# Last matrix as the standing operand in the wide expert units, results turned by the vector engine

## The diff under test

In units of more than one tile (`turned_out`: 16 of the 17):

- `chunk_down` loads a 128 x 128 block of the last matrix as the standing operand and lets the gated product of all tiles move (512 or 384 columns), so that the result has features on the partitions. Before, a 128 x 128 block of the gated product stood and 256 columns of the matrix moved. There are 6 matmuls per slice, in place of 12 (4 tiles) or 9 (3 tiles); the number of moving columns is the same.
- Even units use banks 4 and 5, odd units banks 6 and 7. The first `chunk_down` of a routed unit (all but the first) waits for the result of the unit before the last one instead of the last one.
- `chunk_y` turns the two banks out by two transposes of 32 x 32 squares in place of two copies, and comes after the first split of the next job (`behind`) instead of before it.
- The store of a unit is 8 DMAs with pieces of 128 bytes, in place of one DMA with pieces of 1 KB; the waits on it are counted accordingly.

```diff
+def turned_out(i):
+    return routed(i) and tiles(i) > 1
+
+def stores(u):
+    return DC * P // SQ if turned_out(ROUTED + u) else 1
+
+def stored(b, end):
+    return 16 * sum(stores(v) for v in range(b, end, 2))
...
+        def unit_bank(i, c):
+            return bank[4 + 2 * ((i - ROUTED) % 2) + c]
...
                 sp.wait_ge(s_chunk_added, i + 1)
+                if turned_out(i):
+                    for k in range(P // SQ):
+                        rows_of = y_dram[slot * P:(slot + n) * P, :].rearrange("(s r) (c k f) -> k r c s f", r=SQ, c=DC, f=SQ)
+                        y = y_ring[u % 2][k * SQ:(k + 1) * SQ, 0:n * D].rearrange("r (c s f) -> r c s f", c=DC, f=SQ)
+                        for c in range(DC):
+                            sp.dma_start(rows_of[k, :, c], y[:, c]).then_inc(s_y_out[u % 2], 16)
+                    return
...
-                pool.wait_ge(s_y_out[b], 16 * sum(u % 2 == b for u in range(UNITS)))
+                pool.wait_ge(s_y_out[b], stored(b, UNITS))
...
-                    at_least(dve, s_y_out[u % 2], 16 * (u // 2))
+                    at_least(dve, s_y_out[u % 2], stored(u % 2, u))
...
+                if turned_out(i):
+                    for c in range(DC):
+                        added = dve.transpose(y_ring[u % 2][:, c * n * P:(c + 1) * n * P], unit_bank(i, c)[:, 0:n * P])
+                    added.then_inc(s_chunk_added, 1)
+                    return
...
-                    if m == 0 and i not in (0, HALF_2):
+                    if m == 0 and i not in (0, HALF_2) and not turned_out(i - 1):
                         chunk_y(i - 1)
...
             def behind(i, m):
+                if m == 0 and turned_out(i - 1):
+                    chunk_y(i - 1)
...
-                dve.wait_ge(s_y_out[0], 16 * (UNITS // 2 + 1))
+                dve.wait_ge(s_y_out[0], stored(0, UNITS))
...
                 if m == 0:
-                    at_least(pe, s_chunk_added, i)
+                    at_least(pe, s_chunk_added, i - 1 if routed(i) and i > ROUTED else i)
...
+                if turned_out(i):
+                    high, low = (x[m % 2][:, 0:n * P] for x in (gT_h, gT_l))
+                    for c in range(DC):
+                        at = last_at(m) + c * P
+                        w_h, w_l = into[:, at:at + P], into[:, at + WCOLS:at + WCOLS + P]
+                        for t, (w, a) in enumerate(((w_h, high), (w_l, high), (w_h, low))):
+                            mm = pe.matmul(unit_bank(i, c)[:, 0:n * P], w, a, start=(m == 0 and t == 0),
+                                           stop=(m == HC - 1 and t == 2), skip_group_check=True)
+                    mm.then_inc(s_chunk_down, 1)
+                    return
```

## The program it belongs to

```
def swiglu(x, w1, w3, w2): return silu(x @ w1.T) * (x @ w3.T) @ w2.T

x = x + adj @ (layernorm(x) @ weight) + bias
h = layernorm(x)
scores = softmax(h @ gate_w.T);  top 2 of 8 experts per row -> comb
y = sum over e of comb[:, e] * swiglu(h, w1[e], w3[e], w2[e])   # hidden size 768
x = x + y + swiglu(h, sw1, sw3, sw2)                            # hidden size 1536
```

## Where the time went without the edit

| | before |
|---|---|
| median of 3 runs | 983.58 us |
| the profiled execution, its own time | 984.13 us |
| its span in the trace | 982.2 us |
| TensorE matmul busy | 973.2 us (99%) |
| TensorE weight loads busy | 859.9 us (88%) |
| VectorE busy | 553.2 us (56%) |
| ScalarE busy | 373.3 us (38%) |
| GpSimd busy | 387.6 us (39%) |
| granted TensorE clock | 1.00 of full speed |
| DMA moved | 131.36 MB in 109240 packets, 66320 of them under 512 bytes |

### Profiler output for the unedited kernel

The page is one execution under the profiler, slowest core; times in us unless marked ns, Lnnn a source line. Parts: engine busy times, 40 slices in busy tenths (PEclk is TensorE's granted clock), DMA queues, the critical chain, the costliest instruction groups (busy, mean ns, idle before and its releaser), DMA issues.

```text
span 982.2 us, 14769 instructions
## 1 busy us (share of the span) xinstructions
PE 973.2 (99%) x5499; PEld 859.9 (88%) x5499; DVE 553.2 (56%) x1049; ACT 373.3 (38%) x600; POOL 387.6 (39%) x408
## 2 busy tenths in 40 slices
PE   9999999999999999999999999999999999999998
PEld 5888788788998888898989999898989998888888
DVE  6867666676557553454455445454555455555555
ACT  6743443434343433333333333333333343333332
POOL 1124334344307067707071634537071608523330
PEclk9999999999999999999999999999999999999999
DMA  9687877977631144332433535262433311322221
GB/s 336 197 241 236 267 240 233 273 236 231 208 113 65 33 140 160 115 65 65 91 119 71 168 82 185 71 184 90 92 92 72 107 37 45 92 65 65 65 63 41
DMA packets 109240, 131.36 MB, mean 134 GB/s; under 512 B 66320, under 2 KB 83984, under 8 KB 109168
## 3 DMA queue, kind: packets, MB, share of 16 engines
q1 hardware_dynamic: 98752, 99.60, 35.8%
q0 software_dynamic: 10416, 30.81, 8.8%
HBM read 92.11 MB, written 38.27 MB: 133 GB/s over the span
## 4 chain that ended last, share of the span: by engine, by line
PE 94%; DVE 2%; POOL 2%; issue 1%; ACT 1%; DMA 0%; POOLq 0%; DVEq 0%; ACTq 0%
PE bank L1417 45%; PE bank L1445 23%; PE bank L1324 21%; PE bank L1343 2%; PE bank L1317 2%; DVE adj_l L914 1%; POOL W L624 1%; PE bank L1359 1%; POOL gathered L700 1%; PE bank L1380 1%; DVE logit_hl L994 1%; POOL W L622 0%; PE bank L1373 0%; PE bank L1372 0%; DMA gathered<-y_dram,pos 0%
## 5 line engine op out<-in xcount | busy, mean ns | idle before, releaser
L1417 PE MATMUL bank<-xTc_h,W 128*128 128x512 f32 (+2 forms) x1488 | 455.9, 368 | 0.0
L1417 PEld LDWEIGHTS bank<-xTc_h,W 128*128 128x128 f32 x1488 | 275.5, 188 | 34.9
L1417 PE MATMUL bank<-xTc_l,W 128*128 128x512 f32 (+2 forms) x744 | 274.4, 369 | 0.0
L1191 DVE TENSOR_TENSOR g<-bank,sil 128x512 f32<-128x512 f32 (+2 forms) x186 | 116.5, 626 | 241.7 <-ACT sil L822 241.5
L1445 PE MATMUL bank<-W,gT_h 128*128 128x256 f32 x1302 | 243.4, 284 | 1.9 <-DVE gT_l L1204 1.8
L1445 PEld LDWEIGHTS bank<-W,gT_h 128*128 128x128 f32 x1302 | 210.6, 190 | 16.5 <-DVE gT_l L1204 6.7
L822 ACT ACTIVATE sil<-bank 128x512 f32<-128x512 f32 (+2 forms) x186 | 101.5, 546 | 323.6 <-PE bank L1417 323.5
L1324 PE MATMUL bank<-adj_h,xn_hl 128*128 128x512 f32 (+1 forms) x664 | 202.2, 380 | 2.2 <-DVE adj_l L914 2.0
L1445 PE MATMUL bank<-W,gT_l 128*128 128x256 f32 x651 | 183.9, 282 | 0.0
L1204 DVE TENSOR_TENSOR gT_l<-g,gT_h 128x512 fp32r<-128x512 f32 (+2 forms) x185 | 131.5, 711 | 82.0 <-ACT gT_h L828 82.0
L622 POOL TENSOR_SCALAR W<-raw_w 128x512 fp32r<-128x512 f32 x87 | 66.1, 760 | 254.3 <-PE bank L1445 221.3
(11 more groups left out here) (118 smaller groups left out, 578.3 us busy)
## 6 DMA issues: line engine op xcount, KB each, us to landing
adj_raw<-adj_in SPq DMA_DIRECT2D x65, 512.0 KB, 4.3
raw_w<-experts_in SPq DMA_DIRECT2D x30, 768.0 KB, 4.4
adj_raw<-adj_in SPq DMA_DIRECT2D x26, 384.0 KB, 4.5
sorted_dram<-zrow POOLq DMA_DIRECT2D x54, 128.0 KB, 4.2
sorted_dram<-zrow POOLq DMA_DIRECT2D x20, 256.0 KB, 4.7
xt<-sorted_dram SPq DMA_DIRECT2D x64, 64.0 KB, 2.3
y_dram<-y_ring SPq DMA_DIRECT2D x8, 512.0 KB, 3.3
xt<-sorted_dram SPq DMA_DIRECT2D x64, 48.0 KB, 4.2
```

What stands on the lines that cost most here:

```text
L1191: dve.tensor_tensor(g[b][:, 0:n * P], bank[2 * b + 1][:, 0:n * P], sil[b][:, 0:n * P], ALU.mult).then_inc(s_chunk_product, 1)
L1417: mm = pe.matmul(dst[:, 0:n * P], w, moving, start=(k == 0), stop=(k == 3 * DC - 1))
```

## Expected

The prediction took TensorE to bound the kernel throughout the routed units. Savings of 3.4 us (matmuls), 1.1 us (4-tile wait) and 0.3 us (small waits) made 4.8 us, so 978.8 us, range 977.0 to 981.4 us.

## On the chip

New time over old: 0.9966, so close to no change.

| | before | after |
|---|---|---|
| median | 983.64 us (6 runs, 983.35 to 984.30) | 980.14 us (6 runs, 979.72 to 980.78) |
| ratio to before | | 0.9966, 95% interval 0.9955 to 0.9977 |
| profiled execution, its own time and span | 984.13 us, 982.2 us | 980.78 us, 978.8 us |

The account below looks back on a forecast made before the run.

Parts of the forecast that it names:

- fewer matmuls for the same columns: `chunk_down` slices of 4-tile and 3-tile units: 0.04 us and 0.03 us saved in each of 48, about 3.4 us.
- the wait at the first `chunk_down` of a 4-tile unit: 0.15 us, put down to the split behind VectorE's copies; removal in 7 units saves about 1.1 us.
- The small waits in other units: Waits of the same kind in units other than those 7; their removal may give 0.3 us.
- What was said to be free: Transposes cost VectorE what the copies did; 128-byte stores cost a queue, no engine, with most of a unit to land.
- slow stores: Last wide unit's eight stores end about 9 us after gathers could begin; TensorE waits, about 988 us; called unlikely.

## Looking back

### Why the prediction was nearly right, and where it failed

**What made the kernel faster: fewer matmuls for the same columns.** The prediction took this from the distances of matmuls of different width: 0.04 us in each slice of a 4-tile unit and 0.03 us in each slice of a 3-tile unit, 3.4 us in all. The mechanism was right and the size nearly so: 3.2 us. The slices of `chunk_down` in these units took 121.4 us before, 121.2 us with only the old matmuls put back in the changed kernel, and 118.0 us after. An undisturbed slice went from 1.437 to 1.392 us with six matmuls fewer, and from 1.070 to 1.047 us with three fewer: both times about 7.5 ns for each matmul left out. That the matmuls carry the gain was shown by putting only the old ones back, with the new banks, the new order, the transposes and the stores kept (the rows of the result are then mixed): 983.11 us, beside 983.49 us of the kernel before and 980.14 us of the changed one. By that figure an estimate for a 4-tile slice, with six matmuls fewer, would be 0.015 us; the fp32r matmuls of this trace, at a granted clock of 1.00, show 0.045 us, and the measurement decides.

**The step that failed: the wait at the first `chunk_down` of a 4-tile unit.** The prediction put its 0.15 us down to the split of the gated product standing behind the copies of the last result, and took 1.1 us for its removal. The observation was right and the cause was wrong. The copies were moved behind the split and the wait stayed: about 1.55 us where the next slice took 1.39, in all 8 such units (the prediction counted 7; the first one, behind the shared expert, has it too). The cause is GpSimd. It starts to split the next weights when an expert's last `chunk_down` ends, and its subtraction (1.29 us, operands in SBUF) holds back the vector engine's split, which also reads two operands in SBUF: 1.65 us in place of 0.69. Before, the copies used up time in which the split would have been held back anyway. This was shown from both sides. With GpSimd's start one slice later the changed kernel took 979.19 us and the split 0.69 us; the same edit in the kernel before, with the copies still in front, took it from 983.49 to 982.23 us.

The chain named only TensorE there, and the prediction looked for the nearest extra work on the vector engine. The sign to read was the duration: one `gT_l` of 1.53 us among others of 0.69. A queue of copies makes an operation start late; it does not make it take twice its time. And the copies of 1.29 us that the prediction cited stand at the start of a 3-tile unit. There the split began 2.12 us after the gated product where 1.15 is usual, and that cost TensorE 0.02 us: `chunk_down` took 1.09 us for 1.07. At the start of the 4-tile unit, where TensorE lost 0.15 us, the copies take 1.01 us, and the split began 1.54 us after the gated product where 1.39 is usual; it did so too with GpSimd's later start, when no wait was left. The gated product (`g`) and the split at the 3-tile unit, in the kernel before and then in the changed kernel with the old matmuls put back, where the split goes first:

```profile
604.16 0.56 DVE L1191 TENSOR_TENSOR g<-bank,sil 128x384 f32<-128x384 f32 x1 [1.33 <-ACT sil L822]
606.28 0.55 DVE L1204 TENSOR_TENSOR gT_l<-g,gT_h 128x384 fp32r<-128x384 f32 x1
```

```profile
603.86 0.56 DVE L1223 TENSOR_TENSOR g<-bank,sil 128x384 f32<-128x384 f32 x1 [1.33 <-ACT sil L849]
605.01 0.56 DVE L1236 TENSOR_TENSOR gT_l<-g,gT_h 128x384 fp32r<-128x384 f32 x1 [0.59 <-ACT gT_h L855]
```

**The small waits in other units.** The prediction gave them 0.3 us. The unit of 1 tile gained 0.2 us: its second `chunk_up` took 1.29 us in place of 1.48, also with the old matmuls. The second `chunk_down` of the 8 units of 3 tiles gained another 0.2 us, also with the old matmuls (1.07 us for 1.09). Some 0.25 us more came from three units in which the kernel before had `chunk_up` of 2.12 and 2.13 us in place of 2.08; they are gone also with GpSimd's later start in the kernel before, and their cause is open. About as much as all this was lost in two places that the prediction did not have. In the changed kernel the first two `chunk_up` of every 3-tile unit take 2.12 us in place of 2.08, about 0.6 us in all, of which about 0.2 us came back in the `chunk_down` between them (1.36 us where the other 4-tile slices take 1.39). This loss came with the new matmuls: it is there with plain copies and one store in place of the transposes and the eight stores, and absent when the old matmuls are put back. Which property of them makes it was not tried. And the second job of the last shared half is 0.26 us longer; there TensorE waits for the first gathers, and one of them took 1.17 us for 0.94. The longer gather is there in all three kernels with the new matmuls (the changed one, the one with GpSimd's later start and the one with plain copies); its cause was not tried either.

**What was said to be free was free.** The prediction took the transposes to cost the vector engine what the copies did, and the stores to have time to land. Transposes of 512 columns out of PSUM took 0.71 us at most, where the copies took 0.69, and the stores landed as this line of the changed kernel's trace shows (the store's issues and their landing):

```profile
L572 SPq DMA_DIRECT2D y_dram<-y_ring x128: 316/486/1609, 473.2 to 803.0; - x128
DMA to landing us min/median/max: 1.7/2.0/3.4
```

The last of these issues begins at 803.0 us, so it landed by 807, and GpSimd gathers from 821.5 us on: slow stores, which the prediction named as the strongest way to a longer time (about 988 us), had some 14 us of room. With plain copies and one store in place of them the kernel took 980.50 us, not less than 980.14.

**The sum.** Forecast were 3.4 us by the matmuls, 1.1 us by the 4-tile wait and 0.3 us by small ones: 4.8 us, 978.8 us. The traces show 3.2 us, 0 us and about 0.65 us, and about 0.65 us lost again in the longer `chunk_up` (0.4 us over the wide units) and in the last shared half: 3.2 of the 3.4 us between the spans. The time was 980.14 us, and the range of 977.0 to 981.4 us held it. That the last two terms cancel is luck; the loss was not foreseen.

### What to carry to other kernels

Where TensorE is busy all the time, it can pay to put the operand with the longer free side in motion: the columns stay the same, and every matmul left out gave back some 7.5 ns here, 3.2 us for 432 of them. Before a wait is charged to the work queued in front of an operation, compare that operation's own duration with its usual one; if it is stretched, look at what the engine next to it was doing in that stretch. In this kernel a background job of GpSimd that starts at a unit's boundary meets a place with too little slack: letting it start one slice later brought 1.0 us in the changed kernel and 1.3 us in the kernel before, by the medians.

### What the runs showed of the hardware

A vector-engine `tensor_tensor` with both inputs in SBUF did not run beside a GpSimd `tensor_tensor` that had started first: of the 15 splits of the gated product in the changed kernel's trace that began inside one, 13 took 1.20 to 1.78 us, and the other two, 0.56 and 0.77 us, began within its last 0.25 us, while the 136 that overlapped no work of GpSimd's weight split took 0.69 us at most. It goes both ways: with GpSimd's start moved, its first subtraction took 1.71 us in place of 1.29. The gated product, which has one input in PSUM, began inside such a GpSimd operation 39 times and never took more than 0.69 us. GpSimd's `tensor_scalar`, with one input in SBUF, holds the split back as well: the 10 splits that began with more than 0.4 us of one left took 0.95 to 1.09 us. The Trainium skill, "SBUF — State Buffer", section "🔬 SBUF: two separate sides", says that a vector operation with two SBUF inputs and a GpSimd operation that reads SBUF take an exclusive lock on a shared pair of ports, and that the second waits for the first to end; the trace agrees, with 1.65 us being 1.10 us of waiting and 0.55 us behind it.

The other surprise is how repeatable small differences are. The first two slices of `chunk_up` were longer by 0.04 us in every 3-tile unit of all three kernels with the new matmuls. The fourth gather took 1.16 or 1.17 us in these three and 0.94 or 0.95 us in the three with the old ones (the kernel before, the same with GpSimd's later start, and the changed one with the old matmuls put back). What links either to the matmuls is open. Here the gather is in GpSimd's timeline of the kernel before, then of the one after:

```profile
829.49 0.94 POOL L700 DMA_INDIRECT gathered<-y_dram,pos  x1 [0.30 <-issue]
```

```profile
825.96 1.17 POOL L727 DMA_INDIRECT gathered<-y_dram,pos  x1 [0.31 <-issue]
```
